# A routed expert layer on one core: slot tiles in pairs with stationary weights from two staging buffers, and a front that multiplies x tile by tile

**Profile.** One profiled execution on the slowest core, in us unless ns is written; L12 is line 12 of the kernel. 1 busy time (PEld: TensorE's weight loads), 2 busy tenths in 40 slices (PEclk: granted clock), 3 DMA queues, 4 the chain that ended last, 5 costly groups with the idle time before them and its releaser, 6 DMA issues.

```text
span 179.7 us, 3398 instructions
## 1 busy us (share of the span) xinstructions
PE 168.9 (94%) x1087; PEld 149.3 (83%) x1088; DVE 100.1 (56%) x240; ACT 88.7 (49%) x165; POOL 104.3 (58%) x113
## 2 busy tenths in 40 slices
PE   7699993899999999999999999999999999999982
PEld 6589792789879898898988889898988989988872
DVE  7949999956744444444444444444444444243784
ACT  8564773171255555555544555554555454515730
POOL 8539595072775667677666667666676442440530
PEclk9975699579999999999999999999999999999998
DMA  4999946700111111121111111111111301006942
GB/s 120 293 384 419 300 140 214 250 0 4 44 48 41 47 46 54 50 46 44 44 49 55 44 40 51 44 44 44 50 52 36 52 15 33 29 29 191 299 129 85
DMA packets 14363, 17.79 MB, mean 99 GB/s; under 512 B 1744, under 2 KB 10064, under 8 KB 14352
## 3 DMA queue, kind: packets, MB, share of 16 engines
q1 hardware_dynamic: 11920, 12.66, 22.2%
q0 software_dynamic: 2432, 4.99, 10.3%
HBM read 13.05 MB, written 4.59 MB: 98 GB/s over the span
## 4 chain that ended last, share of the span: by engine, by line
PE 72%; DVE 15%; DMA 6%; issue 2%; SPq 1%; POOLq 1%; ACT 1%; POOL 1%; DVEq 0%
PE p_y L541 18%; PE p_ht L534 9%; PE p_gate L525 5%; PE p_gate L527 5%; PE p_up L527 5%; PE p_up L525 5%; PE p_gate L526 5%; PE p_up L526 5%; DMA rows<-pair_rows 3%; PE p_x L519 3%; PE p_y L481 2%; DVE hidden L711 2%; PE p_ht L481 2%; PE p_up L415 1%; DMA pair_rows<-y_row,dst_row 1%
## 5 line engine op out<-in xcount | busy, mean ns | idle before, releaser
L379 POOL DMA_INDIRECT pair_rows<-y_row,dst_row x38 | 37.4, 984 | 30.3 <-DVE y_row L913 30.0
L373 POOL DMA_INDIRECT slot_in<-mod_rows,src_row x38 | 37.5, 988 | 14.6 <-issue 11.3
L906 DVE TENSOR_TENSOR hidden<-silu,p_up 128x512 f32<-128x512 f32 x38 | 26.2, 688 | 32.5 <-PE p_up L527 32.5
L541 PE MATMUL p_y<-wt_down,ht 128*128 x296 | 39.1, 275 | 0.0
L541 PEld LDWEIGHTS p_y<-wt_down,ht 128*128 128x128 f32 x296 | 36.0, 192 | 0.1
L656 ACT ACTIVATE ht<-p_ht 128x512 f32<-128x512 f32 x38 | 22.7, 597 | 20.3 <-PE p_ht L534 20.3
L652 ACT ACTIVATE silu<-p_gate 128x512 f32<-128x512 f32 x38 | 22.8, 600 | 16.7 <-PE p_gate L527 16.7
L358 POOL TENSOR_TENSOR wt<-raw,wt 128x512 fp32r<-128x512 f32 x12 | 16.1, 1368 | 14.3 <-ACT wt L615 14.3
L913 DVE COPY y_row<-p_y 128x128 f32<-128x128 f32 x37 | 10.8, 292 | 23.6 <-PE p_y L541 23.6
L534 PEld LDWEIGHTS p_ht<-ident,hidden 128*128 128x128 f32 x152 | 18.9, 140 | 4.9
L534 PE MATMUL p_ht<-ident,hidden 128*128 128x128 f32 x152 | 22.8, 272 | 0.0
(11 more groups left out here) (138 smaller groups left out, 278.2 us busy)
## 6 DMA issues: line engine op xcount, KB each, us to landing
raw<-weights SPq DMA_DIRECT2D x8, 512.0 KB, 9.7
mod<-x_t SPq DMA_DIRECT2D x4, 256.0 KB, 4.3
mod_rows<-rows SPq DMA_DIRECT2D x2, 512.0 KB, 3.5
wt_down<-weights SPq DMA_DIRECT2D x1, 1024.0 KB, 6.4
rows<-pair_rows SPq DMA_DIRECT2D x4, 256.0 KB, 5.2
pair_in<-pair_rows SPq DMA_DIRECT2D x4, 256.0 KB, 6.0
out<-acc SPq DMA_DIRECT2D x3, 256.0 KB, 3.5
slot_in<-mod_rows,src_row POOLq DMA_INDIRECT x38, 2.6
```

The source lines that it names most:

```text
L373: nc.gpsimd.indirect_dma_start(slot_in[:, n % RING, :], None, mod_rows[:, :], bass.IndirectOffsetOnAxis(src_row[:, n:n + 1], 0)).then_inc( ...
L379: nc.gpsimd.indirect_dma_start(pair_rows[:, :], bass.IndirectOffsetOnAxis(dst_row[:, n:n + 1], 0), y_row[:, n % RING, :], None).then_inc(y ...
L541: mm = nc.tensor.matmul(p_out[:, 0:H], ht[:, q % 2, c * P:(c + 1) * P], wt_down[:, bass.ds(e, 1), c * H:(c + 1) * H], start=c == 0, stop=c ...
L906: nc.vector.tensor_tensor(hidden[:, q % 2, :], silu[:, q % 2, :], p_up[q % 2][:, :], ALU.mult)\
```

**Starting point.**

| | before |
|---|---|
| median of the runs | 180.82 us |
| the profiled execution | 181.47 us, span 179.7 us |
| PE busy | 168.9 us (94%) |
| DVE, ACT, POOL busy | 100.1, 88.7, 104.3 us |
| DVE product hidden<-silu,p_up (L906), 128x512, x38 | 688 ns |
| ACT silu<-p_gate (L652), 128x512, x38 | 600 ns |
| ACT ht<-p_ht (L656), 128x512, x38 | 597 ns |
| PE weight load in L525, 128x128, x38 | 189 ns mean |
| granted TensorE clock, 60 to 150 us | 1.00 |

**Computes.**

```python
ys = y / sqrt(H)
d = rsqrt(einsum('bi,io->bo', ys * ys, weight * weight) + 1e-8)
m = einsum('bsi,io->bso', x * ys[:, None, :], weight) * d[:, None, :]   # flat: 2048 x 128
probs = softmax(m @ router_w.T)
top_vals, top_idx = top_k(probs, 2)
top_vals = top_vals / (top_vals.sum(-1) + 1e-9)
swiglu(m, g, u, w) = (silu(m @ g.T) * (m @ u.T)) @ w.T
out = x + swiglu(m, shared...) + sum over the two experts of top_vals * swiglu(m, expert...)
```

**Patch.** It does four things.

- The slots of each expert are laid in pairs of tiles: an even number of tiles per expert goes to 16 pair items, and an odd last tile to one of 6 single items. For a pair the weights are stationary in pieces of 128 columns, and the 256 slots of the two tiles stream; the hidden tile comes out with its width on the partitions and is the stationary factor of the down projection as it stands. Singles are worked as before.
- The experts' weights are no longer split ahead. ScalarE and VectorE split the weights of item r+2 from `raw` into one of two buffers `staged`, with the expert read at run time by both; TensorE uses fixed addresses.
- The front computes the modulated rows directly with tokens on the partitions: `d` is spread over all rows by a product with a broadcast column, folded into the weights of each batch, and the router's 7 columns stand beside the 128 (135 columns per tile). The transposed rows for the shared expert are then made by TensorE.
- The order: 8 shared units, items 0 to 8, one shared unit, items 9 to 21, seven shared units. The codes of the slots are summed after unit 7 (unit 5 before). The slot and y rings have 8 tiles in place of 4, hidden has 4 buffers in place of 2, p_y and p_h have one bank each.

```diff
+    SLOT_TILES = (PAIRS + E * (P - 1)) // P          # 38
+    SINGLES = (E - 1) // 2 * 2                       # 6
+    PAIR_TILES = (SLOT_TILES - SINGLES) // 2         # 16
+    FRONT = 8
+    SHARED_AFTER = {8: 1}
-        wt = sb("wt", [P, E + 1, 2, DOWN], F32R)
+        w_shared = sb("w_shared", [P, 2, DOWN], F32R)
+        staged = [sb(f"staged{k}", [P, 2, DOWN], F32R) for k in range(2)]
...
+            def project_pair(i, r):
+                pe.wait_ge(stage_lo_ready, r + 1)
+                pe.wait_ge(xt_lo_ready, r + 1)
+                w, k = staged[r % 2], r % 2
+                for half in range(2):
+                    h = FIRST[i] + half
+                    banks_free(h)
+                    for p_out, at, ready in ((p_gate, 0, gate_ready), (p_up, DFF, up_ready)):
+                        for c in range(2):
+                            cols = slice(at + (2 * half + c) * P, at + (2 * half + c + 1) * P)
+                            mm = three_products(p_out[h % 2][:, c * 2 * P:(c + 1) * 2 * P], w[:, HI, cols],
+                                                w[:, LO, cols], xt_hi[:, k, :], xt_lo[:, k, :])
+                        mm.then_inc(ready, 1)
...
+            def down_pair(i, r, e):
+                pe.wait_ge(hidden_ready, FIRST[i] + 2)
...
+                    pe.wait_ge(y_taken, r)
+                for n in range(2):
+                    for c in range(CHUNKS):
+                        h, at = (FIRST[i] + c // 2) % HIDDEN_RING, c % 2 * 2 * P + n * P
+                        mm = nc.tensor.matmul(p_y[:, n * H:(n + 1) * H], hidden[:, h, at:at + P],
+                                              wt_down[:, bass.ds(e, 1), c * H:(c + 1) * H],
+                                              start=c == 0, stop=c == CHUNKS - 1)
+                mm.then_inc(y_summed, 1)
...
+            for i, (kind, n) in enumerate(ITEMS):                       # TensorE
...
+                if kind == "S" and n == CODES_AFTER:                    # 7
+                    sum_codes()
+                if (kind, n) == ("S", FRONT - 1):
+                    turn_slots(0)
+                    pe.wait_ge(experts_ready, 1)
+                if kind != "S" and n + 1 < ROUTED:
+                    turn_slots(n + 1)
+                if kind != "S" and n % 11 == 0:
+                    experts.extend(experts_of(n, min(11, ROUTED - n)))
+                if i >= 1 and ITEMS[i - 1][0] == "T":
+                    turn_hidden(i - 1, ITEMS[i - 1][1])
+                if i >= 2 and ITEMS[i - 2][0] == "T":
+                    down(i - 2)
+                if i >= 1 and ITEMS[i - 1][0] != "T":
+                    down(i - 1)
...
+            def stage_high(r, e):                                       # ScalarE
+                if r >= 2:
+                    act.wait_ge(up_ready, FIRST[routed(r - 2) + 1])
+                nc.scalar.activation(staged[r % 2][:, HI, :], raw[:, bass.ds(e, 1), :], ACT.Copy)\
+                    .then_inc(stage_hi_ready, 1)
...
+                if kind != "S":                                         # ScalarE, after gate(h), gate(h + 1)
+                    if n + 1 < ROUTED:
+                        slots_high(n + 1)
+                    if n + 2 == len(experts) and n + 2 < ROUTED:
+                        experts.extend(experts_of(n + 2, ROUTED - n - 2))
+                    if n + 2 < ROUTED:
+                        stage_high(n + 2, experts[n + 2])
...
+                if kind != "S":                                         # VectorE, after gated(h), gated(h + 1)
+                    if n + 1 < ROUTED:
+                        slots_low(n + 1)
...
+                    if n + 2 < ROUTED:
+                        stage_low(n + 2, experts[n + 2])
...
+            def modulate(t):                                            # TensorE, front
...
+                mm = nc.tensor.matmul(p_rows[g][:, at * W:(at + 1) * W], x_sb[:, t * P:(t + 1) * P],
+                                      w_mod[:, t // SEQ_TILES, :], start=True, stop=True)
...
+                for i in range(k * BATCH // 2, (k + 1) * BATCH // 2):   # VectorE, front
+                    nc.vector.scalar_tensor_tensor(w_mod[:, i, 0:H], w_sb, ys[:, i:i + 1], d_inv_row[:, i, :],
+                                                   ALU.mult, ALU.mult).then_inc(w_mod_ready, 1)
...
+            for m in range(SLOT_TILES):                                 # GpSimd
+                gather(m)
+                if m >= GATHER_LEAD:                                    # 8
+                    scatter(m - GATHER_LEAD)
```

More of the change, by code:

```diff
@@ L59, in adaln_moe, with routed, tiles_of, item_of_tile @@
     GROUPS = TOP_K * TILES
[L61 to L65, removed]
+    SEQ_TILES = SEQ // P
     N = 512
     BLOCKS = TOKENS // N
-    BLOCK_BATCH = N // SEQ
     BLOCK_TILES = N // P
     HALF = BLOCK_TILES // 2
-    EARLY = BLOCKS // 2
-    assert H == P and BATCH * H == 2 * N and DFF == N and N % SEQ == 0 and BLOCK_TILES % 2 == 0
-    assert TOP_K == 2 and GROUPS <= P and ROUTED <= 2 * P
+    W = H + E
+    SLOT_TILES = (PAIRS + E * (P - 1)) // P
+    SINGLES = (E - 1) // 2 * 2
+    PAIR_TILES = (SLOT_TILES - SINGLES) // 2
+    ROUTED = PAIR_TILES + SINGLES
+    SLOTS = SLOT_TILES * P
+    LAST_START = float((SLOT_TILES - 1) * P)
+    GROUP = N // W
+    ROW_GROUPS = -(-TILES // GROUP)
+    assert H == P and BATCH * H == 2 * N and DFF == N and SEQ % P == 0 and TOKENS & (TOKENS - 1) == 0
+    assert TOP_K == 2 and E % 2 == 1 and SLOT_TILES % 2 == 0 and SLOT_TILES <= 2 * P and GROUP >= 3
+    FRONT = 8
+    SHARED_AFTER = {8: 1}
+    ITEMS = [("S", u) for u in range(FRONT)]
+    for r in range(ROUTED):
+        ITEMS.append(("P" if r < PAIR_TILES else "T", r))
+        for _ in range(SHARED_AFTER.get(r, 0)):
+            ITEMS.append(("S", sum(k == "S" for k, _ in ITEMS)))
+    while sum(k == "S" for k, _ in ITEMS) < BLOCKS * CHUNKS:
+        ITEMS.append(("S", sum(k == "S" for k, _ in ITEMS)))
+    assert sum(k == "S" for k, _ in ITEMS) == BLOCKS * CHUNKS
+    FIRST = [sum(2 if k == "P" else 1 for k, _ in ITEMS[:i]) for i in range(len(ITEMS) + 1)]
+    ITEM_OF = {item: i for i, item in enumerate(ITEMS)}
+    def routed(r):
+        return ITEM_OF["P" if r < PAIR_TILES else "T", r]
+    def tiles_of(r):
+        return (2 * r, 2 * r + 1) if r < PAIR_TILES else (r + PAIR_TILES,)
+    def item_of_tile(m):
+        return m // 2 if m < 2 * PAIR_TILES else m - PAIR_TILES
     with ExitStack() as ctx:
@@ L272, in last_half, with group_tiles, group_of_p, rows_taken @@
             return slice(TILES - (2 - half) * HALF, TILES - (1 - half) * HALF)
+        def group_tiles(g):
+            return slice(g * GROUP, min((g + 1) * GROUP, TILES))
+        def group_of_p(g):
+            n = min((g + 1) * GROUP, TILES) - g * GROUP
+            return p_rows[g][:, 0:n * W].rearrange("p (t c) -> p t c", c=W)
+        def rows_taken(engine, last_tile):
+            last = last_tile // GROUP
+            by_v = sum(g <= last for g in BY_VECTOR)
+            engine.wait_ge(rows_ready_a, last + 1 - by_v)
+            if by_v:
+                engine.wait_ge(rows_ready_v, by_v)
+        def hidden_free(engine, h):
+            i = max(i for i in range(len(ITEMS)) if FIRST[i] <= h)
+            kind, n = ITEMS[i]
+            if kind == "P":
+                engine.wait_ge(y_summed, n + 1)
+            elif kind == "T":
+                engine.wait_ge(ht_turned, n - PAIR_TILES + 1)
+            elif n % CHUNKS == CHUNKS - 1:
+                engine.wait_ge(s_y_summed, n // CHUNKS + 1)
+            else:
+                engine.wait_ge(hidden_used, n - n // CHUNKS + 1)
         @block.sync
@@ L286, in _ @@
-            row_view = mod_rows.rearrange("(t p) h -> p t h", p=P)
[L288 to L304, removed]
+                sp.dma_start(x_sb[:, b * N:(b + 1) * N], x_t[:, b * N:(b + 1) * N]).then_inc(x_in[b], 16)
+            sp.dma_start(raw[:, SHARED, :], weights[:, SHARED, 0:DOWN]).then_inc(shared_in, 16)
+            sp.dma_start(wt_down[:, SHARED, :], weights[:, SHARED, DOWN:RAW]).then_inc(shared_down_in, 16)
@@ new lines, in _ @@
+            for e in range(E):
+                sp.dma_start(raw[:, e, :], weights[:, e, 0:DOWN]).then_inc(raw_in[e], 16)
+                if e == 1:
+                    sp.dma_start(acc[:, :, :], x.rearrange("(t p) h -> p t h", p=P)).then_inc(residual_in, 16)
+            row_view = mod_rows.rearrange("(t p) h -> p t h", p=P)
+            for first in range(0, TILES, TILES // 2):
+                rows_taken(sp, first + TILES // 2 - 1)
+                tiles = slice(first, first + TILES // 2)
+                sp.dma_start(row_view[:, tiles, :], rows[:, tiles, 0:H]).then_inc(rows_stored, 16)
@@ L305, in _ @@
+            sp.dma_start(wt_down[:, 0:E, :], weights[:, 0:E, DOWN:RAW]).then_inc(down_in, 16)
+            for q in range(Y_RING):
+                sp.wait_ge(y_scattered[q], 16 * len(range(q, SLOT_TILES, Y_RING)))
```

(201 more changed lines are left out.)

755 lines of the change are left out of this document (374 added, 381 removed).

**Effect.** New time over old: 1.027, so slower.

The changed kernel took 186.12 us (median of 4 runs, 186.0 to 186.53) and the kernel before 181.16 us beside it. The ratio is 1.027, 95% interval 1.020 to 1.034: slower, by 5 us, where 167.5 us was forecast. The profiled execution has a span of 184.8 us (before 179.7 us). Some runs of the kernel before are slow ones, up to 3% above its fastest (186.24 against 180.38 us), and every ratio here is taken over the fast runs of both kernels, so it need not be the quotient of two medians.

What follows compares the result with a forecast made beforehand. The prediction took TensorE to bound the routed stage, where the change acts most. Pairs -14, earlier routed start -2.5 and later last y row +3.7 on 180.82 us gave about 168 us; it predicted 167.5 us, range 161.5 to 174.

Steps and rivals of the forecast that it cites:

- the shared units start some 5 us sooner: Front: without scaling pass and split of all experts, and with shorter routing arithmetic, shared units start some 5 us sooner.
- TensorE waits some 5 us for the first gathers: Start of the routed stage: codes are summed only after the last of eight units, so TensorE waits some 5 us.
- A pair in about 4.8 us: Routed stage: 24 products of 256 columns in about 2.7 us, a pair in about 4.8 us instead of 5.64.
- Sixteen pairs save 13 to 14 us: Routed stage on TensorE: the sixteen pairs together save 13 to 14 us; the six singles save nothing.
- GpSimd stays just hidden: Routed stage: GpSimd's 0.99 + 0.98 us per tile and issue time, about 2.3 of 2.4 us, stay just hidden.
- splitting the weights per item is hidden: Routed stage: splitting weights per item costs ScalarE and VectorE about 3 us each per pair, hidden.
- One shared unit put between the pairs (2.3 us) and a later last down projection (1.4 us): Routed stage to last y row: these two push the last y row back, +3.7 us in the sum.
- a chain of scatter, reload and combine runs to the end in 22 us: End of the kernel: from the last y row, at 157.59 us, this chain takes 22 us, unchanged, whatever TensorE does.
- The strongest way to the slower side: Pairs: float32r weight loads not hidden, 189 ns per product, 1.8 us more per pair, about 196 us; chance of slower 0.07.

**Why the prediction was wrong.**

It forecast 167.5 us and a clear gain; the kernel became 2.7% slower, 186.12 against 181.16 us. **The main cause of the slowdown is the front.** The first product of the routed stage comes at 55.2 us where it came at 48.9 us, 6.3 us later, and the first pair then runs at half clock. With both front losses taken away (the codes summed behind shared unit 5 again, and no reciprocals of 512 columns) the same kernel took 176.11 us, 3% under the kernel before; each alone gave 5.5 and 4.7 us, enough to reach it. But the front is only half of the miss. That mended kernel started its routed stage at 45.7 us, sooner than forecast, and at 176.11 us was still above the forecast range of 161.5 to 174 us: the pairs saved 5.7 us where 13 to 14 were forecast.

Point by point:

- **That the shared units start some 5 us sooner failed.** They started 4.7 us later (20.91 against 16.25 us). The forecast counted the scaling pass that goes and not what replaces it: the reciprocals of all batches are 2 times 512 columns, 3.35 us each, on the chain, 4.9 times the 0.69 us of a product of that shape. (The Trainium skill, "VectorE: DVE Perf Modes", section "First, the fixed hardware budget", says that Reciprocal is an iterative divide with a repeat count of 8; the trace shows only the long time, which fits.) Spreading the finished reciprocals by a product with the identity brought the start back to 16.17 us. Even then it is no sooner than before, so the 5 us of the forecast were not there at all: GpSimd's split of the shared weights ends last, and VectorE's low parts of the rows only 0.5 us ahead of it.
- **"TensorE waits some 5 us for the first gathers": right, and under-priced.** It sat idle from 47.1 to 51.9 us and again before the second tile, and had 0.50 of its clock from 48.0 to 58.2 us, which cost 0.8 us on a down projection and 1.35 us on the first pair's products. Summing the codes two units earlier gave 5.5 us. It did not give more, because, as the traces have it, that order put the codes' arithmetic ahead of the experts' numbers on VectorE, and the first product then waited until 50.6 us for the first expert's split weights.
- **"A pair in about 4.8 us": right.** It took 4.88 us where nothing disturbed it: 24 products of 0.12 us, and no cost of the weight loads that would have made it 6.6.
- **"Sixteen pairs save 13 to 14 us": mis-sized.** They saved 5.7 us. Of the missing 8, about 1.3 is the 4.88 for 4.8 us, 1.35 the half clock of the first pair, 2.7 the waits for gathers between 83 and 104 us, and some 2 us were lost between 105 and 124 us, where the engines read the second set of expert numbers; that last reason was read from the traces, not tried.
- **That GpSimd stays just hidden, at 2.3 of the 2.4 us that a tile has, failed.** Two things were missing. The sum counted one pause of 0.30 us per tile, but with gather and scatter back to back there are two: 0.99 + 0.98 + 2 times 0.30 is 2.6 us per tile or 5.1 us per pair, more than TensorE's 4.88. And in the changed kernel the instructions took 1.13 and 1.11 us on average, since those that met the 1.22 us difference by which VectorE makes the low parts of an item's weights waited for it: with the difference cut to 128 columns both means fell to 0.98 us and no pair of that stretch waited. (The Trainium skill, "SBUF — State Buffer", section "SBUF: two separate sides", says that a VectorE operation with two SBUF inputs and a GpSimd operation that reads SBUF lock each other out for a whole instruction. The trace agrees in one direction, with 1.98 us for a gather that started inside a difference and 0.97 us for an undisturbed one; a difference that started inside a scatter took its usual 1.23 us.) Without the longer instructions the gathers' lead of eight tiles hid the 5.1 us; with them it was used up by 83 us.
- **That splitting the weights per item is hidden was right in that stretch, and over-priced**: 1.05 us of ScalarE and 1.22 us of VectorE per item where about 3 us each were forecast. What it cost was GpSimd's time, which the forecast had not linked to it.
- **"One shared unit put between the pairs (2.3 us) and a later last down projection (1.4 us)": both right**, and 0.5 us more. The unit cost 2.3. The last down projection stands behind the first projections of two shared units and not of one, 1.4 us, and the six singles themselves took 0.5 us longer.
- **That a chain of scatter, reload and combine runs to the end in 22 us, whatever TensorE does: the time came out, the way did not.** From the last y row the end was 21.4 us away, against 21.2 before. But the chain of waits no longer went through scatter and reload: it stayed on TensorE's last shared units until 173 us and ended with VectorE's additions. That both take the same time is luck.
- **The strongest way to the slower side named the weight loads, and was not what happened.** The slower side came by the front, which the prediction held for a gain.

**What to carry to other kernels.**

Price what an algebraic rewrite puts on the chain by elements and operation, a reciprocal above all, and not by how many passes it removes; a column that is already inverted can be spread by a product. When an order of work changes, follow each result to its first reader (codes to gather to transpose, expert number to register to split weights): a latency that two units of work covered becomes an idle engine, here with TensorE at half clock until 6 us after it had work again. And what is moved up delays what it now stands ahead of: with the codes summed earlier, the expert numbers came 3.5 us later. An engine that is to be "just hidden" has to be priced with every pause between its instructions and with what its new neighbours do to it, not with its mean from the kernel before.

**What the runs showed of the hardware.**

- A reciprocal of 128x512 float32 on VectorE takes 3.35 us; a product of that shape 0.69 us.
- GpSimd's indirect DMA instruction of 128 rows takes 0.97 us, and up to 2.0 us when it starts inside a VectorE difference of two SBUF operands of 1024 columns (1.22 us); two such gathers ended 0.84 and 0.85 us behind the difference. Scatters are held up like gathers (984 to 1112 ns on average, 986 again with the short difference). Back to back there are 0.30 us between two instructions.
- TensorE was idle from 47.1 to 51.9 us. It was granted 0.50 of its clock from 48.0 us on and still until 58.2 us, although it was busy without a gap from 53.3 us, and the full clock then.
- A float32r product of 256 columns with its own weight load keeps a pace of 0.12 us at full clock (0.11 us for a pass of the float32 down projection with 128), and 0.21 us at half clock.
- Reading eleven numbers into ScalarE's registers held it for 1.41 us on the chain of waits, in the kernel that summed the codes early.
